# Decoder kernel on one core: the memory lookup of the last cross attention by batches, and the start of the two masked attentions reordered

**Profile.** The page is one execution under the profiler, slowest core; times in us unless marked ns, Lnnn a source line. Parts: engine busy times, 40 slices in busy tenths (PEclk is TensorE's granted clock), DMA queues, the critical chain, the costliest instruction groups (busy, mean ns, idle before and its releaser), DMA issues. The chain is left out here.

```text
span 1558.8 us, 21320 instructions
## 1 busy us (share of the span) xinstructions
PE 1232.2 (79%) x7082; PEld 625.0 (40%) x7090; DVE 971.2 (62%) x1980; ACT 885.7 (57%) x1831; POOL 557.8 (36%) x681
## 2 busy tenths in 40 slices
PE   8999677266666578977758998968968988979886
PEld 3575342022222234532214554434453434724552
DVE  3674445999999927631758635455538568628742
ACT  3684254699999936874124873144725746624643
POOL 1462024588888844100224114012102124504430
PEclk9999996599999989998879998987989999999998
DMA  4000000000000015111005300025015110000000
GB/s 151 2 2 1 29 9 1 0 0 1 0 1 0 0 75 139 26 35 41 0 1 193 57 2 18 0 64 111 1 57 138 27 57 1 2 0 1 1 1 13
DMA packets 44110, 49.03 MB, mean 31 GB/s; under 512 B 3809, under 2 KB 40801, under 8 KB 42721
## 3 DMA queue, kind: packets, MB, share of 16 engines
q1 hardware_dynamic: 40688, 46.10, 10.3%
q10 hardware_dynamic: 3312, 1.57, 0.3%
HBM read 34.55 MB, written 13.11 MB: 31 GB/s over the span
## 5 line engine op out<-in xcount | busy, mean ns | idle before, releaser
L1597 POOL TENSOR_TENSOR L_attn_z<-L_attn_state,L_attn_r 128x1024 f32<-128x1024 f32 x64 | 150.9, 2359 | 22.0 <-DVE L_attn_state L1583 14.8
L1583 DVE TENSOR_TENSOR_SCAN L_attn_state<-bank,L_attn_w 128x512 f32<-128x512 f32 x128 | 149.0, 1205 | 0.0
L1494 PE MATMUL bank<-L_attn_z,const 128*128 128x512 f32 x256 | 139.0, 672 | 0.3 <-POOL L_attn_z L1601 0.2
L953 DVE CUSTOM_DVE_ANT_0 L_xattn_core_logits<-bank,L_xattn_mask 128x256 f32<-128x256 f32 x256 | 98.6, 422 | 41.1 <-PE bank L722 28.8
L1478 PE MATMUL bank<-L_attn_rows,L_attn_select 128*128 128x512 bf16 x90 | 34.4, 439 | 83.5 <-ACT L_attn_C L1546 46.4
L1534 ACT ACTIVATE L_attn_r<-L_attn_after_dt,L_attn_half_guard,L_attn_A 128x512 f32<-128x512 f32 x128 | 96.5, 801 | 0.0
L1524 ACT ACTIVATE bank<-L_attn_dt,L_attn_A 128x510 f32<-128x510 f32 x128 | 86.4, 675 | 12.9 <-DVE L_attn_state L1583 12.9
L865 ACT ACTIVATE L_xattn_core_probs<-bank 128x512 f32<-128x512 f32 x132 | 71.6, 597 | 29.7 <-PE bank L765 21.1
L1601 POOL TENSOR_TENSOR L_attn_z<-L_attn_z,L_attn_C 128x1024 f32<-128x1024 f32 x32 | 75.8, 2368 | 23.1 <-ACT L_attn_C L1546 23.0
L1564 DVE TENSOR_TENSOR L_attn_w<-bank,L_attn_udt 128x1024 f32<-128x1024 f32 x64 | 78.2, 1222 | 5.0 <-remote 0.9
L1494 PEld LDWEIGHTS bank<-L_attn_z,const 128*128 128x128 f32 x256 | 54.7, 214 | 49.6 <-issue 40.3
(11 more groups left out here) (519 smaller groups left out, 3113.6 us busy)
## 6 DMA issues: line engine op xcount, KB each, us to landing
L_xattn_core_rows<-L_xattn_core_slots SPq DMA_DIRECT2D x48, 96.0 KB, 2.3
L_xattn_core_rows<-L_xattn_core_slots SPq DMA_DIRECT2D x12, 384.0 KB, 5.6
weights<-in_pack_L_ffn SPq DMA_DIRECT2D x2, 2118.5 KB, 8.6
L_xattn_core_slots<-L_xattn_core_k_parts SPq DMA_DIRECT2D x24, 128.0 KB, 2.1
weights<-in_pack_L_ffn SPq DMA_DIRECT2D x1, 2824.0 KB, 12.5
L_xattn_core_slots<-L_xattn_core_q_parts SPq DMA_DIRECT2D x9, 192.0 KB, 2.2
weights<-in_pack_L_xattn SPq DMA_DIRECT2D x1, 1539.5 KB, 6.2
weights<-in_pack_L_attn SPq DMA_DIRECT2D x2, 768.0 KB, 9.7
```

The source lines that it names most:

```text
L953: last = nc.vector.tensor_tensor_reduce(logits[:, c], scores_bank[side][:, c * S:(c + 1) * S], mask[:, 2 * b + c, :], 1.0, MASKED, ALU.add ...
L1494: last = nc.tensor.matmul(y_bank[2 * c + half][:], ident, z[:, g % NS, c], start=False, stop=False, skip_group_check=True)
L1583: nc.vector.tensor_tensor_scan(state[:, g % NS, c, ::step], a_bank[c][:, ::step], w[:, g % 2, c, ::step], 0.0, ALU.mult, ALU.add).then_inc ...
L1597: nc.gpsimd.tensor_tensor(z[:, g % NS], state[:, g % NS], r[:, g % NS], ALU.mult).then_inc(z_done, 1)
```

**Starting point.**

| | before |
|---|---|
| time, 3 runs | 1564.04 us median (1557.89 to 1566.14) |
| profiled execution, its own time | 1560.62 us |
| its span | 1558.8 us, 21320 instructions |
| busy share PE / DVE / ACT / POOL | 79% / 62% / 57% / 36% |
| mean granted clock of PE | 0.913 of 2.4 GHz |
| lookup of L3_xattn (first matmul to first operation of attention8) | 1134.3 to 1170.7 us of the span |
| masked attention core of L1_xattn | 595.9 to 687.1 us |
| masked attention core of L2_xattn | 838.0 to 930.4 us |

**Computes.**

```
logits = q k^T / sqrt(8) + mask      # (batch, head, query, key), mask shared by the heads
out    = softmax(logits) v
```

```
scores = probe(x) ctx^T ; place = argmax(scores)      # per batch, 256 x 256
k, v   = Wkv(ctx)[place]                              # one k and one v head, shared
out    = softmax(q k^T / sqrt(8)) v
```

**Modification.** Three edits in `attention8`, only where there is a mask, and one in L3_xattn.

1. LEAD is 4 instead of 6 with a mask. PE's and DVE's loops run four pairs ahead; there are 8 warming matmuls instead of 12.
2. `mask_rest` is the buffer `gathered`, which holds one batch. ACT rounds batches 0 and 1, rounds the rest of batch 0, then rounds batches 2 and 3. Its rounding of the rest of batch b (b = 1, 2, 3) stands behind take_shifts(b - 1).
3. POOL does both subtractions of batch 0 first (`split_mask(0)`), and those of batch n + 1 behind the split of the maxima of quad n (n = 0, 1, 2). ACT's wait for the whole mask moves from the exps of quad 1 to the first `gather`.
4. The five blocks of the lookup become one block, batch by batch. The scores stay in the banks (two chunks in each of banks 0 to 3), and DVE reads them there; the copies of the scores are gone. DVE does maxima, search, cast and comparison for one batch (`pick_keys(b)`), with the copies of q between batches 1 and 2. PE turns and gathers two batches at a time. All copies of `pickT` are on ACT.

```diff
-    NP, NQ, LEAD = 2 * NG8 * B, NG8 * B, 6
+    NP, NQ, LEAD = 2 * NG8 * B, NG8 * B, 4 if masked else 6
-            mask_rest = probs[1]
+            mask_rest = gathered
+            def round_rest_of_mask(b):
+                act.wait_ge(mask_less, b + 1)
+                nc.scalar.activation(mask_parts[:, 1, b], mask_rest[:], ACT.Copy).then_inc(mask_rounded2, 1)
             if masked:
                 for b in range(B):
                     nc.scalar.activation(mask_parts[:, 0, b], flat_mask(b), ACT.Copy).then_inc(mask_rounded, 1)
-                for b in range(B):
-                    act.wait_ge(mask_less, b + 1)
-                    nc.scalar.activation(mask_parts[:, 1, b], mask_rest[:, b], ACT.Copy).then_inc(mask_rounded2, 1)
+                    if b == 1:
+                        round_rest_of_mask(0)
...
             take_shifts(0)
+            if masked:
+                round_rest_of_mask(1)
             for p in range(NP):
                 if p % 2 == 1 and p // 2 + 1 < NQ:
                     take_shifts(p // 2 + 1)
+                    if masked and p // 2 + 2 < B:
+                        round_rest_of_mask(p // 2 + 2)
...
+            def split_mask(b):
+                pool.wait_ge(mask_rounded, b + 1)
+                if b >= 1:
+                    pool.wait_ge(mask_split, b)
+                nc.gpsimd.tensor_tensor(mask_rest[:], flat_mask(b), mask_parts[:, 0, b], ALU.subtract
+                                        ).then_inc(mask_less, 1)
+                pool.wait_ge(mask_rounded2, b + 1)
+                nc.gpsimd.tensor_tensor(mask_parts[:, 2, b], mask_rest[:], mask_parts[:, 1, b], ALU.subtract
+                                        ).then_inc(mask_split, 1)
...
                 nc.gpsimd.tensor_tensor(part[2], rest8, part[1], ALU.subtract).then_inc(shifts_split, 1)
                 own += 3
+                if masked and n + 1 < B:
+                    split_mask(n + 1)
```

More of the change, by code:

```diff
@@ L2275, in L3_xattn @@
-            with ExitStack() as inner:
-                own = Sems(nc, inner, "L3_xattn_pick")("own")
-                block = inner.enter_context(nc.Block())
-                @block.vector
-                def _(dve):
-                    chain = Chain(dve, own)
-                    for c in range(2 * B):
-                        last = nc.vector.max(top[:, c, :], scores[:, c])
+            sem = Sems(nc, prep, "L3_xattn_memory")
+            probe_done, q_done, scores_done, kv_done = (sem(n) for n in ("probe_done", "q_done", "scores_done", "kv_done"))
```

148 lines of the change are left out of this document (105 added, 43 removed).

**Effect.** Change in run time: -1.2%.

| | before | changed kernel |
|---|---|---|
| time | 1561.39 us median of 4 (1557.89 to 1566.14) | 1543.53 us median of 4 (1539.17 to 1546.54) |
| ratio | | 0.9881, 95% interval 0.984 to 0.9923 |
| profiled execution: time, span | 1560.62, 1558.8 us | 1546.54, 1544.7 us |
| PE's granted clock, mean | 0.913 | 0.912 |

A forecast was written before the change was run, and what follows sets the result against it. The prediction saw no single engine bounding the lookup (PE works, pauses for DVE, works) and masked starts held by six pairs of maxima and POOL's mask. Gains of 12.0 + 3.4 = 15.4 us gave 1546.5 us, range 1538.5 to 1554.5.

The forecast's parts named there:

- PE's sum 20.8 us: Lookup: PE's matmuls one behind the other, probe to values, with the turning at 4.0 us, take 20.8 us.
- two waits of 0.9 us for `pickT`: Lookup: keys(0) and keys(1) each wait on PE for ACT's copy of the `pickT` just turned, 1.8 us in all.
- DVE on banks: nothing, range 0 to 2: Lookup: maxima and searches reading banks instead of SBUF add nothing to the time; range 0 to 2 us.
- The smallest slack: Lookup: DVE has each batch's `pick` ready before PE wants it, by at least 2.3 us.
- First `shifted` 4.7 us earlier: Masked core start: with LEAD 4 the first `shifted` starts at about 603.9 instead of 608.58, 4.7 us earlier.
- Given back by POOL 2.2 us: Masked core, quads 1 to 3: late POOL splits cost PE 0.4, 0.8 and 0.6 us, DVE 0.4; 2.2 in all.
- Two pairs of scores behind the start, 0.8 us: Masked core: two pairs of scores move from ahead of the first `shifted` to behind it, costing 0.8 us.
- Each masked core 1.7 us shorter: Both masked attentions: 4.7 - 2.2 - 0.8 = 1.7 us gained in each, 3.4 us for both.
- The middle at nothing: Middle of masked cores: four pairs of lead cover POOL's split, so no loss taken; above, 3.6 us.
- Clock 1.00 throughout the lookup: Lookup sign: PE's granted clock in the changed kernel's profile is 1.00 throughout.
- The sum: Whole kernel: 12.0 us from the lookup plus 3.4 us from both masked attentions, 15.4 us less.
- POOL waits hidden: Rival for the masked attentions: waits on POOL are hidden, each gains 3.9, in all 19.8 us; about 1542; chance 0.17.

The follow-up runs named there:

- new lookup alone: The kernel before with only the new one-block lookup, keeping LEAD 6 and the old order of the mask: 1546.05 us.
- busy pause: The kernel before, plus nine matmuls of 512 columns that nobody reads on PE in the lookup block where only DVE works: 1564.54 us.
- the run that waited 5.83 us: The changed kernel with PE's first turning in the lookup held back until DVE has picked for all four batches: 1550.17 us.
- masked edits alone: The kernel before with both masked edits (lead of four, new mask order) and the old five-block lookup: 1558.75 us.
- mask in halves: The changed kernel with the two subtractions of mask batches 1 to 3 behind successive quads, ACT's rounding between them: 1537.99 us, median of 4.
- five pairs ahead in the masked cores: The kernel with the mask in halves, with LEAD 5 instead of 4 where there is a mask: 1547.29 us.

**Why the prediction was right, and where its terms were off.**

- **Lookup, PE's sum 20.8 us.** Right in its terms: from 1136.33 to the end of the last value matmul at 1157.55 it is 21.2, and that with 1.5 us of slow probe. With the probe at the upper level (new lookup alone, 1136.70 to 1156.52) it is 19.8, 1.0 below the sum, because the records overlap where they meet: the row of twelve kv matmuls lasts 1.55 us, and the next row starts 1.38 us behind its start. The turning is 1.95 and 2.03 us for 16, 4.0 for 32 as taken. "TensorE: Matmul & The Clock Gate", section "What's actually happening", of the Trainium skill says that activity releases the clock; the run with the busy pause agrees (3.81 against 6.7 us, with and without work in the pause), and so does the run that waited 5.83 us (3.78 for 16).
- **Lookup, two waits of 0.9 us for `pickT`.** This is the mis-sized term: measured 0. I took keys(h) to need both copies, but its first matmuls read only the first batch of the two, and that copy is made while PE still turns the second. The lookup was to gain 12.0 and gained 13.6, or 15.0 with the probe at the upper level: 12.0, 1.8 for these waits, 1.0 for the overlap above and 0.3 at the end (1.54 for 1.8). It lasted 22.8 us, below the 23.5 to 26 that the prediction named as its sign.
- **DVE on banks: nothing, range 0 to 2.** Right: a maximum takes 420 ns on a bank and took 411 in SBUF, a search 422 and 419 ns, a quarter of the comparison 0.69 us.

```profile
L2400 DVE FIND_INDEX8 L_xattn_place<-L_xattn_top,bank 128x8 uint32<-128x256 f32 x8 | 3.3, 422 | 0.0
L2397 DVE MAX8 L_xattn_top<-bank 128x8 f32<-128x256 f32 x8 | 3.0, 420 | 4.7 <-PE bank L2307 4.7
```

The term that the prediction cites from the Trainium skill, "VectorE: DVE Perf Modes", section "The TRN2 errata — SBUF-src ops pay a fixed extra latency per instruction", would be 65 ns an operation, an estimate from that table's 120 and 58 cycles at 0.96 GHz. The traces have 9 and 3 ns, so for these two operations the measurement decides against it. The smallest slack was less than the 2.3 us worked out: batch 3 was ready at 1152.12 and its turning began at about 1153.0, halfway through the record of 1151.99.
- **First `shifted` 4.7 us earlier.** Measured 4.83 and 5.45. With the lower clock in the start it was less: between the new lookup alone and the masked edits alone, 13.36 and 9.40 in the L1 core, 4.0.
- **Given back by POOL 2.2 us, as 0.4, 0.8 and 0.6 and 0.4 of DVE.** Measured about 1.6: by pair 5, 3.25 of the 4.83 were left, and the kernel with the mask in halves, in which POOL never stands for ACT between these quads, has a rest 1.57 us shorter. The place was right, the largest at quad 2 (0.95 against 0.8), the others hardly seen. The reason is the distance of the splits: 1.16 + 0.74 + 1.16 + 1.07 = 4.1 us where ACT is free, not the 4.4 that I took with 0.3 for the crossings and 1.2 for the split; and 4.9 at quad 2, where ACT's queue adds 0.86.
- **Two pairs of scores behind the start, 0.8 us.** Consistent: the rest of a core is 2.50 us longer than before in both, and 0.93 us of it is left when the mask is in halves. Both give-backs together were taken as 3.0.
- **Each masked core 1.7 us shorter.** Measured 2.50 and 2.95, so 5.45 for 3.4. The mechanism was right and each term a little off: 0.9 us more from the earlier start, 1.0 less given back, and 0.2 in the run-up ahead of the first L722, which no edit touches.
- **The middle at nothing.** Nearly: one late turning in each masked core waited 0.49 us for POOL (674.15 in the L1 core), no other there from 618 us on.
- **Clock 1.00 throughout the lookup.** Wrong for its first window (0.69), for a reason outside the new block.
- **The sum.** 15.4 was forecast, the changed stretches give 19.1, and the time shows 17.9 in the medians. The 3.7 us above the forecast are 1.6 from the lookup and 2.1 from the masked cores. That the time came within 3 us of the forecast is in part luck: the terms missed by 3.7 us in the same direction, and the untouched stretches, of which the prediction had none, took 5.0 us the other way in the profiled pair. Rival "POOL waits hidden" (1542) is nearer in time than the forecast, but its mechanism is not what the trace shows: a wait of 0.95 us stands in both cores.

**What to carry to other kernels.**

When an engine's stream asks another in-order engine for a small result, look at what stands ahead of the answer there; put work of its own between asking and using, as the two halves did, rather than only moving the pair. How far a pipeline runs ahead and the order of the side work that feeds it are one choice: each alone lost here, both together gained. And split a serial helper by batch before making it faster: the pause of 9.6 us went because each batch's turning could start behind its own picks, and its clock came back with it.

**What was not expected of the hardware.**

The clock at one place of the program is not the same in each execution. The four probe matmuls took 1.95 us before, 1.96 with the new lookup alone and 3.46 in the changed kernel, behind the same 2.85 us of idle time. The core of L3_xattn, where it is unchanged, took 76.7 to 77.6 us in ten traces, but 81.35 with the busy pause and 81.63 with five pairs ahead in the masked cores. The windows of the busy-pause kernel show it:

```profile
1184.00:1191.00 7.00, 6.81 (x33) 3.12 (x32) 5.06 (x9) 0.62 (x2) 1.80 (x8) 0.55 0.40 122
1191.00:1196.00 5.00, 5.00 (x40) 2.89 (x38) 3.22 (x6) 3.57 (x8) 0.90 (x4) 0.50 0.54 161
```

and the same windows of the kernel before:

```profile
1184.00:1191.00 7.00, 6.74 (x54) 3.33 (x53) 6.57 (x12) 2.83 (x6) 2.35 (x11) 1.00 0.41 118
1191.00:1196.00 5.00, 4.70 (x63) 2.60 (x64) 3.58 (x6) 3.86 (x9) 1.23 (x6) 1.00 0.53 154
```

PE is at least as busy in the first as in the second, with a granted clock of 0.50 to 0.55 against 1.00. The core of L3_attn, unchanged in twelve of the thirteen traces, was between 86.9 and 92.3 us in these. What decides it stays open: these runs don't tell whether the matmuls in the pause brought the lower clock into the core behind, as one kernel without them (five pairs ahead) had it too. In the busy-pause kernel itself the L1 core, unchanged and some 500 us ahead of them, took 102.15 instead of 99.89 us. Its granted clock over 607 to 613 was 0.57, where the kernel before has 1.00:

```profile
607.00:613.00 6.00, 5.83 (x36) 3.41 (x36) 3.71 (x19) 1.39 (x4) 1.19 (x6) 0.57 0.46 134
```

The kernel before:

```profile
607.00:613.00 6.00, 5.53 (x54) 3.44 (x52) 4.98 (x27) 2.86 (x6) 1.52 (x8) 1.00 0.45 134
```

For reading a result it means that a stretch of unchanged code can differ by some 5 us between two executions, more than a masked edit here is worth.
